# Both query projections of a head in its steps 0 and 1, and GpSimd's split of the next head's weights in step 2

### What does this kernel compute?

```python
x = L0_attn_x                      # (1, 2048, 256), float32
xn = layernorm(x)
k = einsum('ihd,bpd->biph', W_K, xn)     # 16 heads, 128 per head
q = einsum('ihd,bpd->biph', W_Q, xn)
v = einsum('ihd,bpd->biph', W_V, xn)
scores = einsum('biph,biqh->biqp', k, q)
mask = tril(ones(2048, 2048))
attn = softmax((scores * mask - 1e10 * (1 - mask)) / sqrt(128))
z = einsum('biqp,biph->biqh', attn, v)
out = einsum('df,bqf->bqd', W_O, z_flat)
# ffn: silu(xn W1) * (xn W3), a Walsh-Hadamard transform, W2
return x + out + ffn(xn)
```

### Which lines change?

`KQ_ITEMS` and `ITEMS` are reordered so that Q 1 precedes Q 2. TensorE projects Q 1 in step 0 instead of step 2 and Q 2 in step 1 as before, with the copies of ScalarE and VectorE moved to the same steps. GpSimd splits the query and key weights of the next head in step 2, after Q 2, instead of in step 3, after Q 1.

```diff
--- before.py
+++ after.py
@@ -76,7 +76,7 @@
     FIRST_PART = {7: 8, 6: 12, 5: 7, 4: 6}
 
 
-    KQ_ITEMS = [("Q", 2), ("Q", 1), ("K", 3), ("Q", 3), ("Q", 0), ("K", 0), ("K", 1), ("K", 2)]
+    KQ_ITEMS = [("Q", 1), ("Q", 2), ("K", 3), ("Q", 3), ("Q", 0), ("K", 0), ("K", 1), ("K", 2)]
 
     V_ITEMS = [3, 2, 0, 1]
     V_AT = {1: [3], 3: [2], 4: [0, 1]}
@@ -84,7 +84,7 @@
 
 
 
-    ITEMS = [("O", 3), ("Q", 2), ("O", 4), ("O", 5), ("Q", 1), ("K", 3), ("O", 6),
+    ITEMS = [("O", 3), ("Q", 1), ("Q", 2), ("O", 4), ("O", 5), ("K", 3), ("O", 6),
              ("O", 7), ("Q", 3), ("O", 0), ("O", 1), ("Q", 0), ("K", 0), ("K", 1), ("K", 2), ("O", 2)]
     ITEM = {item: n for n, item in enumerate(ITEMS)}
     RING = 2
@@ -389,8 +389,8 @@
                             back -= 1
                         if not (first and back) and not (over and not back):
                             add(h + back, z)
-                    if s == 3 and more and not over:
-                        pool.wait_ge(projected, kq_count(h, ("Q", 1)))
+                    if s == 2 and more and not over:
+                        pool.wait_ge(projected, kq_count(h, ("Q", 2)))
                         split_qk(h + 1, 2 * h + 2)
                     if s == 4 and not over:
                         if not first:
@@ -595,8 +595,8 @@
                         exponential(h, s, 2)
                     if s in O_SMALL and not absent(O_SMALL[s][0]):
                         output(h + O_SMALL[s][0], O_SMALL[s][1])
-                    if s in (1, 2) and not over:
-                        kq_to_hi(h, ("Q", 3 - s))
+                    if s < 2 and not over:
+                        kq_to_hi(h, ("Q", s + 1))
                     if s == 3 and more and not over:
                         kq_to_hi(h, ("K", 3))
                     if s >= 5 and more and not over:
@@ -799,8 +799,8 @@
                         kq_to_lo(h, ("K", 1))
                     if not over:
                         transpose_blocks(h, s, 1)
-                    if s in (1, 2) and not over:
-                        kq_to_lo(h, ("Q", 3 - s))
+                    if s < 2 and not over:
+                        kq_to_lo(h, ("Q", s + 1))
                     if s == 3 and more and not over:
                         kq_to_lo(h, ("K", 3))
                     if s >= 5 and more and not over:
@@ -961,7 +961,7 @@
                     if s == 0 and pos < 3:
                         pe.wait_ge(proj_lo, kq_count(h - 1, ("K", pos)))
                     if s == 4 and pos == 0:
-                        pe.wait_ge(proj_lo, kq_count(h, ("Q", 1)))
+                        pe.wait_ge(proj_lo, kq_count(h, ("Q", 2)))
                     n = min(BANK, (j + 1) * P - b * BANK)
                     qs, ks = slice(j * P, (j + 1) * P), slice(b * BANK, b * BANK + n)
                     mm3(bank(pos, 0, n), (q_hi[:, qs], q_lo[:, qs]), (k_hi[:, ks], k_lo[:, ks]), True, True
@@ -1016,7 +1016,7 @@
                         project_kq(h, ("K", 0))
                     if s in O_SMALL and not absent(O_SMALL[s][0]):
                         output(h + O_SMALL[s][0], O_SMALL[s][1])
-                    if s == 2 and not over:
+                    if s == 0 and not over:
                         project_kq(h, ("Q", 1))
                     if s == 6 and more:
                         project_kq(h, ("Q", 0))
```

### Where does the old version spend its time?

One profiled execution on the slowest core, in us unless ns is written; L12 is line 12 of the kernel. 1 busy time (PEld: TensorE's weight loads), 2 busy tenths in 40 slices (PEclk: granted clock), 3 DMA queues, 4 the chain that ended last, 5 costly groups with the idle time before them and its releaser, 6 DMA issues.

```text
span 1588.2 us, 26374 instructions
## 1 busy us (share of the span) xinstructions
PE 1377.6 (87%) x8104; PEld 1218.1 (77%) x8104; DVE 960.3 (60%) x2133; ACT 936.8 (59%) x1879; POOL 994.9 (63%) x660
## 2 busy tenths in 40 slices
PE   3899999698979797979797979797989898988885
PEld 2788887587868686868686868686878787878785
DVE  7733200666766676767666666767675757676760
ACT  3322344466757575757676666666666667676763
POOL 3600000277767686777777777777767776778685
PEclk7999999899989998999999999999999989999997
DMA  3100166697989898898989898989898989898895
GB/s 134 64 1 0 48 189 187 193 252 217 255 231 248 238 247 238 232 254 229 256 222 258 226 259 221 250 233 252 229 249 235 246 229 253 233 252 234 240 245 163
DMA packets 229305, 335.12 MB, mean 211 GB/s; under 512 B 46352, under 2 KB 189840, under 8 KB 224656
## 3 DMA queue, kind: packets, MB, share of 16 engines
q1 hardware_dynamic: 229264, 334.65, 76.6%
HBM read 173.08 MB, written 161.48 MB: 211 GB/s over the span
## 4 chain that ended last, share of the span: by engine, by line
POOL 31%; issue 27%; PE 19%; DMA 11%; SPq 6%; DVE 3%; ACT 2%; POOLq 1%; DVEq 0%; ACTq 0%
POOL pt_lo L375 20%; DMA scratch<-raw 8%; POOL acc L366 7%; PE ps L822 7%; PE ps L823 6%; SPq L287 6%; PE ps L824 6%; DMA pt_lo<-scratch 2%; POOL v_lo L380 1%; POOL wqk_lo L353 1%; POOL wqk_hi L351 1%; DVE k_lo L667 1%; DMA raw<-w3t 1%; DVE w_raw L632 0%; ACT raw L543 0%
## 5 line engine op out<-in xcount | busy, mean ns | idle before, releaser
L375 POOL TENSOR_TENSOR pt_lo<-pt_lo,pt_hi 128x640 fp32r<-128x640 f32 (+11 forms) x384 | 660.5, 1751 | 219.8 <-ACT pt_hi L552 218.9
L543 ACT ACTIVATE raw<-ps,had 128x1024 f32<-128x1024 f32 (+7 forms) x384 | 330.0, 867 | 238.5 <-DVE had L757 227.3
L764 DVE STREAM_TRANSPOSE raw<-raw 128x2048 f32<-128x2048 f32 (+15 forms) x256 | 322.0, 1292 | 75.0 <-ACT raw L543 72.5
L822 PE MATMUL ps<-pt_hi,v_hi 128*128 128x256 f32 (+1 forms) x1152 | 328.9, 286 | 13.6 <-POOL v_lo L380 8.8
L823 PE MATMUL ps<-pt_lo,v_hi 128*128 128x256 f32 (+1 forms) x1152 | 333.6, 290 | 0.0
L824 PE MATMUL ps<-pt_hi,v_lo 128*128 128x256 f32 (+1 forms) x1152 | 331.7, 288 | 0.0
L552 ACT CAST pt_hi<-pt_lo 128x640 fp32r<-128x640 f32 (+11 forms) x384 | 285.8, 812 | 49.2 <-DMA pt_lo<-scratch 48.3
L754 DVE TENSOR_REDUCE had<-ps 128x1 f32<-128x1024 f32 (+1 forms) x256 | 237.9, 949 | 45.1 <-PE ps L824 44.9
L822 PE MATMUL ps<-k_hi,q_hi 128*128 128x512 f32 (+3 forms) x640 | 236.5, 369 | 6.3 <-ACT raw L543 6.2
L822 PEld LDWEIGHTS ps<-pt_hi,v_hi 128*128 128x128 f32 x1152 | 226.0, 196 | 20.3 <-POOL v_lo L380 12.0
L824 PE MATMUL ps<-k_hi,q_lo 128*128 128x512 f32 (+3 forms) x640 | 234.0, 366 | 0.0
(11 more groups left out here) (102 smaller groups left out, 2419.0 us busy)
## 6 DMA issues: line engine op xcount, KB each, us to landing
all_values<-raw SPq DMA_DIRECT2D x16, 1024.0 KB, 5.0
v_next<-all_values SPq DMA_DIRECT2D x16, 1024.0 KB, 7.9
scratch<-raw SPq DMA_DIRECT2D x16, 1024.0 KB, 5.8
pt_lo<-scratch SPq DMA_DIRECT2D x64, 256.0 KB, 4.6
scratch<-raw SPq DMA_DIRECT2D x16, 960.0 KB, 5.8
pt_lo<-scratch SPq DMA_DIRECT2D x64, 240.0 KB, 4.4
scratch<-raw SPq DMA_DIRECT2D x16, 896.0 KB, 5.5
pt_lo<-scratch SPq DMA_DIRECT2D x64, 224.0 KB, 4.2
```

What stands on the lines that cost most here:

```text
L375: pool.tensor_tensor(lo, lo.bitcast(F32), hi.bitcast(F32), ALU.subtract).then_inc(pt_lo_done, 1)
L543: act.activation(to[:, first // P:(first + n) // P], ps[:, a * BANK:a * BANK + n].rearrange("p (i g k) -> p i g k", g=4, k=BLK), ACT.Exp, ...
L764: dve.transpose(v, v).then_inc(blocked, 1)
L822: pe.matmul(dst, a[0], b[0], start=start, stop=False, skip_group_check=True)
```

### How fast was the old version?

| what | value |
|---|---|
| time, median of 3 runs | 1587.08 us (1586.83 to 1588.34) |
| profiled execution: its time / its span | 1590.14 us / 1588.2 us |
| busy: PE / PE weight load | 1377.6 us (87%) / 1218.1 us (77%) |
| busy: VectorE / ScalarE / GpSimd | 960.3 (60%) / 936.8 (59%) / 994.9 us (63%) |
| one head in the middle, 940.0 to 1020.7 us | PE busy 70.64, GpSimd busy 59.86 us, DMA share 0.88 |
| granted TensorE clock, 940-945 / 945-950 / 950-955 / 955-960 / 960-965 us | 1.00 / 0.77 / 0.50 / 0.71 / 1.00 |

### What happened to the run time?

The kernel now needs 4.7% less time.

The changed kernel takes 1512.55 us (median of 4 runs, 1512.25 to 1515.03) against 1587.57 us before (4 runs): a ratio of 0.9531, 95% interval 0.9514 to 0.9547. That is 75.0 us less. The profiled execution has a span of 1510.3 us, against 1588.2 us.

What follows compares the result with a forecast made beforehand. The prediction took SyncE's loop of bring, send and store landing to bound a head as tightly as TensorE; 15 x 5.8 = 87 us off 1587 gave 1500 us, 8 times in 10 between 1474 and 1527 us.

Steps and rivals of the forecast that it cites:

- The wait should vanish, and the split fits into GpSimd's idle.: Before K 3 in step 3: TensorE's 113.8 us wait goes; the split fits GpSimd's 4.34 us idle without delaying the subtractions.
- The whole stall would come back only if TensorE alone bounded a head: Per head: the full 7.6 us plus the slow clock's cost returns only if SyncE's equally tight loop does not bound it.
- 15 x 10 us: Larger gain over 15 heads, ending at 1437 us, if stores landed faster at the new pace.
- 5.8 us a head, 15 times, 87 us.: SyncE's step with the stall falls from 15.2 to about 9.4 us, saving 5.8 us a head, 87 us in all.
- The product near 950.5: Without the stall, the product behind K 3 that SyncE's bring waits for was expected near 950.5 on the profile's timeline.
- the 3.5 us in the forecast: In the formerly stalled step: product expected near 950.5, SyncE's store expected to land near 954.
- the copies of Q 1 in step 0 hold up the exponentials there: ScalarE and VectorE in step 0: 0.6 us a head or more lost, ending at 1597 us; slower by over 0.2%: chance 0.02.
- Stores that land faster at the new pace: SyncE's loop: faster landings would make the gain larger, 15 x 10 us, ending at 1437 us; no separate chance given.
- other products hold back the brings: SyncE's brings: waiting for other TensorE products would make the gain smaller; no size or separate chance given.

### Why was the prediction right, and where its size was off?

The forecast was 1500 us (1474 to 1527); the kernel takes 1512.55 us.

**Main cause of the gain.** GpSimd's split of the next head's weights stands one step earlier, so TensorE no longer stops before it projects K 3, and the product behind K 3 no longer holds up SyncE, which waited for it before it could bring rows back. TensorE's wait for the split went from 113.8 us to nothing, SyncE's wait for products from 74.3 to 0.3 us, and the time fell by 75.0 us. With the split moved alone and the old order of the queries, the kernel took 1512.11 us; with the new order of the queries alone, 1587.58 us.

**"The wait should vanish, and the split fits into GpSimd's idle."** Right. GpSimd's subtractions still wait 1.52 us for ScalarE behind the split.

**"The whole stall would come back only if TensorE alone bounded a head; SyncE's loop (bring the rows back, send the next ones, wait for the store to land) is as tight."** Right, and it is what kept the forecast near. From the stall and the slow clock behind it TensorE alone promised 15 x 10 us. The step of SyncE's loop with the stall went from 14.55 to 9.32 us, the length of its neighbours, and the other seven steps of a head did not move (65.67 and 65.50 us). What TensorE gained beyond that it spends in other waits: for `z_lo` 68.0 us instead of 39.5, for `pt_lo` 23.7 instead of 4.8. In a head of 74.3 us SyncE's stream waits 33.4 us for stores and 0.4 us for an engine, and issues in the rest. With half of the bytes of the brings left out in heads 1 to 15, and every engine's instructions as they were, the kernel took 0.950 of the changed kernel's time, and SyncE began to wait for TensorE, 133.8 us. With K 3 computed three times, 2.8 us more work a head, it took 1516.25 us; this says less, as 2.3 of the 2.8 us fell into a wait of TensorE right behind K 3. The Trainium skill, page "DMA: Bandwidth & Descriptors", section "Two DMAs through the same engine are not ordered", says that a transfer which reads what an earlier one writes has to be held back by the issuing engine until the earlier one's completion semaphore has arrived. By that rule the landing of each store lies in SyncE's loop, and the trace agrees: 127 waits of 4.3 us, 540.6 us in all.

**"5.8 us a head, 15 times, 87 us."** This term was too large. It was read from one head, whose step took 15.17 us, at the long end: over the heads the step took 13.8 to 15.2 us, 14.55 in the mean, so the step gained 5.23 us. And it gained them in 14 heads, not 15: in the first head the bring behind the stall has no product of an earlier head to wait for. 14 x 5.23 is 73 us. A total for this was in the waits of SyncE before the change, 74.3 us for products of TensorE; a forecast from that row would have been 1513 us.

**"The product near 950.5", 6.4 us behind the start of K 3.** It came 9.1 us behind it. TensorE stood 2.29 us for `z_lo` right after K 3, and then the granted clock fell once more: 0.71 in the five microseconds from 910, with matmuls of 256 columns 0.21 us apart where they are 0.12 apart before it. That cost nothing, since the product still ended 1.6 us before SyncE issued the bring that needs it, but the slack was less than half of the 3.5 us in the forecast.

**The other ways it could go.** That the copies of Q 1 in step 0 hold up the exponentials there did not occur: with the new order of the queries alone the ratio to before was 1.0006. Stores that land faster at the new pace did not come (SyncE waited 545.7 us for them before and 540.6 after), nor did other products hold back the brings (0.3 us).

**What stays open.** How much of the loop is SyncE's serial issuing and how much the rate of the transfers was not separated. Both are in it: SyncE's stream spends 40.5 of the 74.3 us of a head on issues, and the same number of issues with half of the bytes brought back took 5% off. With the brings of the small rows cut in two, four more issues a step and the same bytes, the kernel took 74 us more than the changed one, 0.58 us a step in the mean for 1.82 us of added issue; but the transfers also went in more packets, and half of the cost fell in one step of a head. With the sends issued ahead of the brings the kernel took 1528.23 us, as one serial order was only changed for another.

### What carries over to other kernels?

Where an engine stands still, look for who waits behind it and for how long in all: SyncE's 74.3 us, not TensorE's 113.8, was what the stall cost. Before a stall is priced, see whether a second loop (here bring, send, landing) runs without slack in every other step; here it did, and the stalled step shrank only to the length of its neighbours. Take the total over all occurrences rather than one occurrence times their number. And when work is added to see whether an engine sets the time, put it where the engine does not wait anyway: here most of it ran inside a wait and tested little.

### What did the runs show of the hardware?

The time from issue to landing of a store depends on what was issued shortly before it: the 1024 KB store took 5.9 us behind eight brings with 3.64 us of issue, 4.7 us behind twelve that carry the same bytes with 5.5 us, and 3.9 us behind eight brings of half the bytes.

The granted clock fell after a short idle as well as after a long one. Before the change it was 0.50 of full speed from 950 to 955 us, behind a stall of 7.84 us. After the change it was 0.71 from 910 to 915 us, behind an idle of 2.29 us that ended at 908.56: matmuls ran about 0.12 us apart until 909.5, then for some 3 us 0.21 us apart, and 0.12 again from 912.9. The Trainium skill, page "TensorE: Matmul & The Clock Gate", section "Wait — 56ns, not 53.3ns?", gives the distance of matmuls as the columns divided by 1.2 GHz in the low state, and by 2.4 GHz plus about 2.5 ns in the high one. For 256 columns that makes an estimate of 213 and 109 ns. The trace has 0.21 and 0.12 us, so the stretch ran at 1.2 GHz and agrees there; at 2.4 GHz it is some 10 ns slower. In the kernel with K 3 computed three times there was no idle at that place, and the clock stayed at 1.00 from 900 to 915 us; it fell to 0.66 from 920 to 925, behind an idle of 1.74 us.
